# A new order of TensorE's work in a 16-head cross-attention stage

**Profiler page.** How to read it: one execution, slowest core, us unless ns; L and a number is a source line. 1 busy time by engine, 2 the same in 40 slices (tenths; PEclk the granted TensorE clock), 3 DMA queues, 4 the chain that set the end, 5 groups by cost and what they waited for, 6 DMA issues and landing times. The chain is left out here.

```text
span 4449.9 us, 78711 instructions
## 1 busy us (share of the span) xinstructions
PE 3714.4 (83%) x29083; PEld 2317.9 (52%) x29083; DVE 2334.1 (52%) x4867; ACT 1825.2 (41%) x2753; POOL 1365.1 (31%) x874
## 2 busy tenths in 40 slices
PE   6998983279879999896997899999999678777776
PEld 2676762135457777443553555555656345443444
DVE  3778776722355555225994455555555345543622
ACT  4665650134444444344321334343444255444522
POOL 0554540000020000002662567666666312210200
PEclk8999985589989999898997899999999699888878
DMA  2222210001003332110000000000000000000075
GB/s 53 67 68 58 73 42 0 0 32 52 29 24 86 87 83 58 66 39 14 0 1 18 17 16 21 16 21 16 21 16 11 9 7 0 7 7 4 3 190 153
DMA packets 51588, 165.22 MB, mean 37 GB/s; under 512 B 18842, under 2 KB 20701, under 8 KB 51341
## 3 DMA queue, kind: packets, MB, share of 16 engines
q1 hardware_dynamic: 51469, 163.69, 13.3%
HBM read 162.41 MB, written 1.22 MB: 37 GB/s over the span
## 5 line engine op out<-in xcount | busy, mean ns | idle before, releaser
L1257 DVE TENSOR_REDUCE max_parts<-ps 112x3 f32<-112x1500 f32 x256 | 440.5, 1721 | 519.5 <-PE ps L1107 519.5
L1051 POOL TENSOR_TENSOR added_probs<-added_probs,probs_t 125x1792 f32<-125x1792 f32 x128 | 509.5, 3980 | 59.4 <-ACT probs_t L1234 49.9
L1234 ACT ACTIVATE probs_t<-ps 125x1792 f32<-125x1792 f32 x192 | 319.4, 1664 | 476.7 <-PE ps L1133 476.7
L1107 PE MATMUL ps<-keys_t,q_masked 32*112 32x500 f32 x1536 | 285.5, 630 | 54.3 <-DVE max_parts L1257 41.5
L1130 PE MATMUL ps<-q_masked,keys_t 32*125 32x224 f32 x3072 | 302.2, 375 | 3.0 <-ACT neg_max_rows L1227 0.5
L397 POOL MEMSET vin<- 128x64 f32 x6 | 0.9, 152 | 979.9 <-SPq L365 979.9
L1740 ACT ACTIVATE hidden<-ps,expert_w 128x448 f32<-128x448 f32 x272 | 172.1, 633 | 240.1 <-PE ps L1711 217.1
L2407 POOL TENSOR_SCALAR scores<-scores,top 112x1500 f32<-112x1500 f32 x32 | 178.0, 5563 | 301.6 <-DVEq L2632 301.6
L1133 PE MATMUL ps<-neg_max_rows,ones 1*125 1x224 f32 x3072 | 265.9, 356 | 0.0
L2147 POOL TENSOR_TENSOR faded<-state,work 128x256 f32<-128x256 f32 x112 | 125.4, 1120 | 446.7 <-issue 353.2
L1711 PE MATMUL ps<-x_norm,expert_w 128*128 128x448 f32 x544 | 220.5, 550 | 15.7 <-DMA expert_w<-in_L0f_e 8.1
(11 more groups left out here) (440 smaller groups left out, 7596.9 us busy)
## 6 DMA issues: line engine op xcount, KB each, us to landing
ctx_t<-in_ctx_t SPq DMA_DIRECT2D x64, 562.5 KB, 4.3
ctx_cols<-in_ctx_t SPq DMA_DIRECT2D x64, 562.5 KB, 6.1
ctx_r<-in_ctx_r SPq DMA_DIRECT2D x64, 509.2 KB
ctx_rows<-in_ctx_r SPq DMA_DIRECT2D x32, 509.2 KB
gate_rows<-gates_l SPq DMA_DIRECT2D x16, 896.0 KB, 5.3
expert_w<-in_L0f_e SPq DMA_DIRECT2D x9, 514.5 KB, 3.6
expert_w<-in_L1f_e SPq DMA_DIRECT2D x8, 514.5 KB, 3.7
ctx_r<-in_ctx_r SPq DMA_DIRECT2D x64, 59.1 KB
```

What stands on the lines that cost most here:

```text
L1051: pool.tensor_tensor(added[:, :, :, :], before, pt[:, u % 3], ALU.add).then_inc(units_added, 1)
L1107: mm = pe.matmul(k.bank(MAX_BANK + i % 3, 0, K3, p1=R), qm[group(g), par, at:at + R], kt[group(g), par, c * K3:(c + 1) * K3], start=True, ...
L1234: act.activation(pt[:, u % 3], score_banks(), ACT.Exp).then_inc(exp_done, 1)
L1257: dve.tensor_reduce(parts[:, par, 3 * w:3 * w + 3], k.ps[0:R, MAX_BANK:MAX_BANK + 3, 0:K3], AX.X, ALU.max).then_inc(tops_read, 1)
```

**Old kernel.**

- time, median of 3 runs (lowest to highest): 4464.83 us (4439.46 to 4467.45)
- the profiled execution: time, span: 4451.72 us, 4449.9 us
- first start of a wave (L1107), last start of an activation (L1234): 2427.0 us, 3487.2 us
- 3000 to 3100 us: PE, DVE, ACT, POOL busy: 95.68, 51.01, 41.25, 69.56 us
- 3000 to 3100 us: granted clock of PE: 1.00
- one sequence, from a start of the keys (L1082) to the next, 3009.46 to 3041.37: 31.9 us

**Reference program.**

```python
def _L2_xattn_ref(x, y, Wq, bq, Wkv, bkv, Wo, bo):
    N_HEADS = 16
    b, l, d = x.shape
    m = y.shape[1]
    h = N_HEADS
    dh = d // h
    q = (jnp.einsum('bld,ed->ble', x, Wq) + bq).reshape(b, l, h, dh)
    kv = (jnp.einsum('bmc,ec->bme', y, Wkv) + bkv).reshape(b, m, h, 2 * dh)
    k, v = (kv[..., :dh], kv[..., dh:])
    scale = 1.0 / jnp.sqrt(jnp.asarray(dh, x.dtype))
    att = jax.nn.softmax(jnp.einsum('blhd,bmhd->blmh', q, k) * scale, axis=2)
    out = jnp.einsum('blmh,bmhd->blhd', att, v).reshape(b, l, d)
    return jnp.einsum('bld,ed->ble', out, Wo) + bo
...
x = x + _L2_xattn_ref(_layernorm(x, axis=-1), ctx_768, L2_xattn_Wq, ...)
```

**Modification.** In the loop body of PE, units 3 and 5 of the scores are no longer split around a wave. The other pieces of the second half of the body change places, and the keys are split in two parts. The order after wave 2 was: sums 1, first half of scores 3, wave 3, second half of scores 3, sums 2, wave 4, scores 4, wave 5, sums 3, first half of scores 5, wave 6, second half of scores 5, sums 4, wave 7, keys 0 to 2, sums 5. It is now: sums 1, scores 3, wave 3, sums 2, scores 4, wave 4, sums 3, wave 5, scores 5, wave 6, sums 4, keys 0 and 1, wave 7, keys 2, sums 5. The amount of work and the waits that each piece asks for are the same.

```diff
                     if more(b):
                         tops(b + 1, other, 2)
                     sums(b, par, 1)
-                    scores(b, par, 3, (0,))
+                    scores(b, par, 3)
                     if more(b):
                         tops(b + 1, other, 3)
-                    scores(b, par, 3, (1,))
                     sums(b, par, 2)
+                    scores(b, par, 4)
                     if more(b):
                         tops(b + 1, other, 4)
-                    scores(b, par, 4)
+                    sums(b, par, 3)
                     if more(b):
                         tops(b + 1, other, 5)
-                    sums(b, par, 3)
-                    scores(b, par, 5, (0,))
+                    scores(b, par, 5)
                     if more(b):
                         tops(b + 1, other, 6)
-                    scores(b, par, 5, (1,))
                     sums(b, par, 4)
+                    if before(b, 2):
+                        keys(b + 2, par, i * 16 + 32, range(2))
                     if more(b):
                         tops(b + 1, other, 7)
                     if before(b, 2):
-                        keys(b + 2, par, i * 16 + 32, range(3))
+                        keys(b + 2, par, i * 16 + 32, range(2, 3))
                     sums(b, par, 5)
```

**Predicted.** PE's work plus its few waits was taken to bound the stage; +0.7 us a sequence times 31 gave +22 us, taken as +18 because some may be hidden. Forecast 4483 us, range 4450 to 4508.

**Effect.** New time over old: 1.0053, so slower.

The changed kernel takes 4476.3 us in the median of 20 runs (4461.29 to 4491.36), against 4452.53 us (4434.51 to 4480.2) of the kernel before, run beside it. The ratio is 1.0053, with a 95% interval of 1.0037 to 1.0069: about 24 us slower. In a second set of runs on one chip it was 1.0050 (1.0027 to 1.0073). The ratios are estimated from all the runs together, so they can differ a little from the quotient of two medians.

The account below looks back on a forecast made before the run.

Parts of the forecast that it names:

- PE bounds the stage: Where the change acts: PE busy 95.68 of 100 us at full granted clock, so PE's work plus few waits sets time.
- The least distance of waves: Between wave starts: 1.15 us to the read, 1.72 of read, then handover, so at least 2.93 us apart.
- the waits ahead of wave 5: Between waves 4 and 5 only sums, leaving a wait of 1.0 us; between 5 and 6 scores, leaving 0.3.
- A new wait of 0.4 us ahead of the row matmuls: After wave 7: 3.2 us of read and negation against wave 1.03, last keys 0.9 and last sums 0.9.
- partly hidden: At wave 0, which now waits for the keys: some added wait may be hidden, so +18 us rather than +22.
- Waits of 1.7 us in place of 1.0: PE's waits in each sequence: +0.7 us, times 31 is +22 us.
- The strongest way to a faster kernel: In the stage: queued PE work absorbs the new waits, all of the 1.0 us goes, kernel about 4433 us.

**Why the prediction was right.**

The main cause of the measured slowdown: PE now has only one unit of sums to do between waves 4 and 5, and stands idle for 0.94 us in each sequence until VectorE has read the row maxima of wave 4 out of the three PSUM banks that wave 5 needs. With half of scores 5 moved into that gap, sums 4 one gap up, and the rest of the change kept, the sequence fell from 32.45 to 31.58 us (before: 31.90) and the kernel from a ratio of 1.0050 to 1.0009.

- That PE bounds the stage, at full clock, so only its waits can be won or lost. Right: the amount of work is the same, the clock is 1.00 in the middle of both traces, and PE's busy share went from 95.7 to 94.4%. The Trainium skill, "Perfetto Trace Analysis", section "Identifying the Most-Contended Engine", calls matmul busy time a poor measure of the distance to the roofline; no run here measures that distance. What the traces show is that a PE at 95.7% busy still lost 0.55 us a sequence by order alone, and won 0.32 by another order.
- The least distance of waves, 1.15 us to the read + 1.72 of read + handover = 2.93 us, and from it the waits ahead of wave 5 (forecast 1.0, measured 0.94) and wave 6 (0.3, measured 0.32), and none ahead of waves 3, 4 and 7. Right, but for a small size: behind a wave that did not wait itself, as ahead of wave 5, the read comes after 1.07 us and the distance is 2.85. The same page of the Trainium skill, section "Optimization Strategy", says that the same bubble repeating on the engine that should be full can mean too little SBUF or PSUM for the next tile. The trace agrees in that wave 5 waits for its PSUM banks in sequence after sequence; no run here gives the waves more banks.
- A new wait of 0.4 us ahead of the row matmuls, for the negated maxima, partly hidden because wave 0 waited for the new keys before. Right in kind: the row matmuls start 0.30 us later behind the last sums than before, and wave 0 gets 0.29 back. It was hidden not in part but whole. And it is not what made the kernel slow: the kernel with the gap ahead of wave 5 filled kept this wait and came out at a ratio of 1.0009.
- Waits of 1.7 us in place of 1.0. This difference was mis-sized: 0.31 of the old 1.0 us belongs to wave 1, which the diff does not touch and which still waits 0.31, but the new 1.7 leave it out. Counted on both sides, the forecast's own waits come to +1.0 us a sequence. The strongest way to a faster kernel, all of the 1.0 us gone and 4433 us, therefore asked for more than the change could reach.
- Two terms that the sum did not have. Cutting the keys in two: from their start, whole, to the sums behind them it took 2.72 us; in two pieces it takes 1.87 + 1.04 = 2.91 us, which is 0.19 us a sequence or 6 us in all. The Trainium skill, "TensorEngine Tiling (Array Packing)", section "Tiling Modes", says that changing the tiling mode drains the engine. The keys use 97 rows of the array and a wave 32, so this would fit; no run here takes such a change apart from the rest. And the scores left whole take PE less time: scores 3 with wave 3 took 2.69 us when the wave stood between the halves and take 2.57 now, and scores 5 with the wave beside them took 2.80 and take 2.61 (waits of PE's matmuls left out), 0.31 us a sequence less together. Why is not shown; in the halved order the weight loads of waves 3 and 6 waited 0.21 and 0.32 us for the maxima while matmuls of scores still ran.
- The sum: forecast +0.7 us a sequence, less a hidden part, or +18 us; the sequence took +0.55, 31 times which is 17 us, and the whole kernel about 24 us. By the trace the 0.55 is +0.6 of waits ahead of the waves (0.31 + 0.94 + 0.32 for 0.31 + 0.18 + 0.31 + 0.18), +0.2 for the cut keys, nothing for the negation, and -0.3 for the whole units, which leaves under 0.1 open. So that 18 and 17 us agree this well is partly luck: the omitted wave 1, the wait that was hidden whole, the cut keys and the cheaper units cancel. The step from the sequence to the kernel holds within the intervals. The range of 4450 to 4508 us held the time; its width was for the scatter between executions, and the 3 runs of before stood 12 us above its later median of 4452.53.

**What to carry to other kernels.**

Where one engine fills a single set of buffers and another empties it, the least distance of two fillings is nearly fixed (fill, read and handover, here 2.85 to 2.93 us). Write down what other work the order leaves between each two of them: every gap with less work than the distance becomes a wait, and work piled into other gaps does not pay it back. Halved units are worth their trouble if they even out such gaps. Two moves that each lose alone may lose less together (here the new order with the keys left whole lost 1.36 us a sequence, the keys split around wave 7 in the old order 1.00, and both together 0.55), so walk the whole loop through once, with starts from the trace, before judging either.

**What the runs showed of the hardware.**

The same kernel met different clocks at the stage's start. The stretch from 2490 to 2500 us in the first and then in the second profile of the changed kernel; the granted clock is the third number from the end, and PE's busy time stands right behind the comma:

```profile
2490.00:2500.00 10.00, 8.96 (x135) 5.39 (x135) 5.16 (x3) 4.37 (x3) 8.66 (x3) 1.00 0.02 4
...
2490.00:2500.00 10.00, 10.00 (x85) 5.40 (x86) 3.44 (x2) 2.52 (x2) 6.36 (x2) 0.50 0.01 2
```

In the first the clock was at 1.00 (2.4 GHz) from 2480 us on; in the second it stayed at 0.50 (1.2 GHz) in each 10 us from 2450 to 2520 and reached 1.00 only at 2530, although PE was busy for 9.4 to 10.0 of each 10 us from 2460 on. Ahead of it, from 2400 to 2450 us, PE had run few matmuls in both (77 and 79), at clocks of 0.64 and 0.63. Why the two executions differ stays open. From the first to the last row matmuls the first took 1005.7 us and the second 1029.8 us (2467.0 to 3496.8), with the same 32.45 us in the middle. Two profiled executions of one kernel can thus differ in this stage by 24 us, more than the 17 that the change costs there: the length of a sequence in the steady middle is the surer measure, and the ratio of many runs the other.
